# Eight result places, gathers seven tiles ahead, and a reordered first stage in a fused audio tower

### What does this kernel compute?

```python
D = dct_basis(512)                              # orthonormal, 512 x 512
h = einsum('bfh,kh->bfk', frames(pad(x)), D)    # 256 clips x 32 frames x 512

x = layernorm(layernorm(h)) * ln_g + ln_b
q_s, k_s, v_s = x @ wq + bq, x @ wk + bk, x @ wv + bv      # 8 heads of 64
q_p, k_p = x @ wqp + bqp, x @ wkp + bkp                    # 8 heads x 4 points x 3
logits = q_s.k_s / 8 - (|q_p|^2 + |k_p|^2 - 2 q_p.k_p) * pscale
h = h + softmax(logits) @ v_s @ wo + bo

z = layernorm(h)
e = sum(z[..., 0:1] > BINS, -1)                 # 0 to 7, for each row
h = h + z @ W[e]                                # W is 8 x 512 x 512
```

### Which lines change?

It has two parts. In the last stage the group of the loop becomes 16 tiles; the results get a buffer of their own with eight places (before, four places in `prob_t`), the rows are gathered into a ring of eight, and a gather runs seven tiles ahead of the store. The first tiles and the last ones take their row numbers straight from `index`, and the first store is issued ahead of the last block's scatter of row numbers. In the first stage the DCT and the weights of queries and keys are loaded ahead of the samples; gains and biases are loaded as rows and turned by TensorE; the products with the shift become weighted sums on VectorE (`weighted_sum`, over the four chunks of channels) and one product with a column of ones for each; the folds of all three weights run before the frames of block 0 are transposed; two of the four frame tiles of block 0 are folded by VectorE; and the copies of `pscale` go to GpSimd. The low parts of the scaled weights lie in the buffers of the frames.

```diff
-GROUP = 8
+GROUP = 16
 GROUPS = -(-FTILE // GROUP)
 LAST = FTILE - GROUP * (GROUPS - 1)
-EARLY = 2 * GROUP
+RING = 8
+AHEAD = RING - 1
+assert LAST <= AHEAD < GROUP
+EARLY = GROUP
...
+        w_l = (xt_l, xt_h)
+        with ExitStack() as results:
+            res = sb("expert_rows", [P, RING, C], f32, results)
...
+            sp.dma_start(raw_dt[:, :, :, :].rearrange("p a b n -> p (a b n)"), dct_in[:, 0:2 * HOP]).then_inc(dt_in_s, 16)
+            for n, w in enumerate((wq, wk)):
+                sp.dma_start(raw_s[:, n, :, :].rearrange("p (two c) n -> p two c n", two=2), by_channel(w))\
+                    .then_inc(w_in_s[n], 16)
+            sp.dma_start(dsum[:, :], dct_in[:, 4 * HOP:5 * HOP]).then_inc(dsum_in_s, 16)
...
             sp.wait_ge(xs_zero, 1)
             load_samples(0, True)
-            sp.dma_start(dsum[:, :], dct_in[:, 4 * HOP:5 * HOP]).then_inc(dsum_in_s, 16)
-            for n, w in enumerate((wq, wk)):
-                sp.dma_start(raw_s[:, n, :, :].rearrange("p (two c) n -> p two c n", two=2), by_channel(w))\
-                    .then_inc(w_in_s, 16)
+            for n, src in enumerate((bqp, bkp)):
+                sp.dma_start(bias_p[0:POINTS, n:n + 1], points_by_parity(src.rearrange("(a p) -> a p", a=1)),
+                             allow_slow_non_contiguous=True).then_inc(point_bias_in_s, 16)
+            sp.dma_start(ps_c[:, :], pscale.rearrange("(p a) -> p a", a=1),
+                         allow_slow_non_contiguous=True).then_inc(bias_in_s, 16)
             sp.dma_start(raw_dct[:, :, :, :].rearrange("p a b n -> p (a b n)"), dct_in[:, 2 * HOP:4 * HOP]).then_inc(dct_in_s, 16)
-            sp.dma_start(raw_v[:, :, :].rearrange("p (two c) n -> p two c n", two=2), by_channel(wv)).then_inc(wv_in_s, 16)
...
+            sp.dma_start(raw_v[:, :, :].rearrange("p (two c) n -> p two c n", two=2), by_channel(wv)).then_inc(wv_in_s, 16)
             load_samples(1, False)
...
-            def gather(u, k):
-                if not (isinstance(u, int) and u < GROUP):
-                    pool.wait_ge(index_now_d, u - GROUP + 2)
-                    pool.nop(nofuse=True)
+            def gather(k, ids, rows):
                 pool.indirect_dma_start(
-                    out=g[:, k, :], out_offset=None,
-                    in_=h1_dram[0:ROWS - BLOCK, :] if isinstance(u, int) and u < EARLY else h1_dram,
-                    in_offset=bass.IndirectOffsetOnAxis(ap=index_now[:, k:k + 1], axis=0))\
-                    .then_inc(g_in[k], 16)
-            def store(u, k):
-                pool.wait_ge(res_ready, u + 1)
+                    out=g[:, k, :], out_offset=None, in_=h1_dram[0:rows, :],
+                    in_offset=bass.IndirectOffsetOnAxis(ap=ids, axis=0)).then_inc(g_in[k], 16)
+            def gather_known(u):
+                if u >= RING:
+                    pool.wait_ge(res_ready, u - RING + 1)
+                pool.nop(nofuse=True)
+                gather(u % RING, index[:, u:u + 1], ROWS - BLOCK if u < EARLY else ROWS + 1)
+            def store(done, k, ids):
+                pool.wait_ge(res_ready, done)
                 pool.nop(nofuse=True)
                 pool.indirect_dma_start(
-                    out=out_rows, out_offset=bass.IndirectOffsetOnAxis(ap=index_now[:, k:k + 1], axis=0),
-                    in_=res[:, k % 4, :], in_offset=None, bounds_check=ROWS - 1, oob_is_err=False)\
-                    .then_inc(res_out[k % 4], 16)
+                    out=out_rows, out_offset=bass.IndirectOffsetOnAxis(ap=ids, axis=0),
+                    in_=res[:, k, :], in_offset=None, bounds_check=ROWS - 1, oob_is_err=False)\
+                    .then_inc(res_out[k], 16)
...
-                pool.wait_ge(index_now_d, 1)
-                pool.nop(nofuse=True)
-                for k in range(GROUP):
-                    gather(k, k)
+                pool.wait_ge(index_d[0], 1)
+                for u in range(RING):
+                    gather_known(u)
                 row_means(i, False)
                 for t in range(T):
                     deviation(i, t)
+                gather_known(RING)
+                store(1, 0, index[:, 0:1])
                 scatter_ids(i, False)
...
+            def early_tiles():
+                for u in range(1, EARLY):
+                    if u + RING < EARLY:
+                        gather_known(u + RING)
+                    store(u + 1, u % RING, index[:, u:u + 1])
+                    if u == PICK_BEHIND:
+                        pick(1, NBLOCK)
+                    if u == OTHERS_FROM:
                         for t in range(T):
                             pool.wait_ge(h1_stored[t], 16 * NBLOCK)
-                    if (k + 4 < LAST or not last) and not (isinstance(w, int) and u + 4 < GROUP):
-                        gather(u + 4, (k + 4) % GROUP)
-                    store(u, k)
-                    if isinstance(w, int) and u == PICK_BEHIND:
-                        pick(1, NBLOCK)
+                        pool.wait_ge(index_d[1], 1)
+                    for v in range(EARLY, EARLY + AHEAD):
+                        if u == OTHERS_FROM + (v - EARLY) // 2:
+                            gather_known(v)
+            def group(w):
+                for k in range(GROUP):
+                    u = GROUP * w + k
+                    ahead = (k + AHEAD) % GROUP
+                    pool.wait_ge(index_now_d, u - EARLY + 2)
+                    pool.nop(nofuse=True)
+                    gather((k + AHEAD) % RING, index_now[:, ahead:ahead + 1], ROWS + 1)
+                    store(u + 1, k % RING, index_now[:, k:k + 1])
+            def last_tiles():
+                for u in range(FTILE - LAST, FTILE):
+                    store(u + 1, u % RING, index[:, u:u + 1])
...
-            act.dma_start(ps_c[:, :], pscale.rearrange("(p a) -> p a", a=1),
-                          allow_slow_non_contiguous=True).then_inc(bias_in_s, 16)
-            for dst, src in ((gain, ln_g), (shift_c, ln_b)):
-                for two in range(2):
-                    act.dma_start(dst[:, 2 * two:2 * two + 2], src.rearrange("(c p two) -> two p c", two=2, p=P)[two, :, :],
-                                  allow_slow_non_contiguous=True).then_inc(gain_in_s, 16)
+            for n, src in enumerate((ln_g, ln_b)):
+                act.dma_start(gain_rows[2 * n:2 * n + 2, :], src.rearrange("(c n) -> c n", c=2)).then_inc(gain_in_s, 16)
             for n, w in enumerate((wqp, wkp)):
                 act.dma_start(raw_p[:, :, n * POINTS:(n + 1) * POINTS].rearrange("p (two c) n -> p two c n", two=2),
                               by_channel(w)).then_inc(wp_in_s, 16)
-            act.dma_start(raw_dt[:, :, :, :].rearrange("p a b n -> p (a b n)"), dct_in[:, 0:2 * HOP]).then_inc(dt_in_s, 16)
-            for n, src in enumerate((bqp, bkp)):
-                act.dma_start(bias_p[0:POINTS, n:n + 1], points_by_parity(src.rearrange("(a p) -> a p", a=1)),
-                              allow_slow_non_contiguous=True).then_inc(vec_in_s, 16)
-            for dst, src in ((bias_s[:, 0:PAIRS], bq), (bias_s[:, PAIRS:2 * PAIRS], bk), (v_bias[:, :], bv)):
-                act.dma_start(dst, src.rearrange("(c p) -> p c", p=P),
-                              allow_slow_non_contiguous=True).then_inc(vec_in_s, 16)
+            for n, src in enumerate((bq, bk, bv)):
+                act.dma_start(vec_rows[CC * n:CC * (n + 1), :], src.rearrange("(c p) -> c p", p=P)).then_inc(vec_in_s, 16)
...
+            for n in range(2):
+                act.wait_ge(w_in_s[n], 16)
+                for j in range(CC):
+                    weight_high(n, j)
+                for u in range(n * CC, (n + 1) * CC):
+                    folded_high(u)
+            act.wait_ge(sum_d, CC)
+            act.wait_ge(w_low, CC)
             for t in range(T):
-                square(0, t)
-            for u in range(CC):
-                folded_high(u)
-            act.wait_ge(w_in_s, 2 * 16)
-            for j in range(CC):
-                weight_high(0, j)
-            for u in range(CC, 2 * CC):
-                folded_high(u)
+                folded_high(2 * CC + t)
+                if t >= 1:
+                    square(0, t - 1)
+            square(0, T - 1)
             for t in range(T):
                 frames_high(0, t)
-            for j in range(CC):
-                weight_high(1, j)
-            for u in range(2 * CC, 3 * CC):
-                folded_high(u)
...
+            def weighted_sum(n, weight, factor):
+                dst = sum_of(n)
+                dve.tensor_scalar(dst, weight[:, 0, :], factor[:, 0:1], None, ALU.mult).then_inc(sum_d, 1)
+                for j in range(1, CC):
+                    dve.wait_ge(sum_d, CC * n + j)
+                    dve.scalar_tensor_tensor(out=dst, in0=weight[:, j, :], scalar=factor[:, j:j + 1], in1=dst,
+                                             op0=ALU.mult, op1=ALU.add).then_inc(sum_d, 1)
+            weighted_sum(0, points_w[:, :, 0:2 * POINTS], shift_c)
...
```

(206 more changed lines are left out.)

67 lines of the change are left out of this document (37 added, 30 removed).

### What did one profiled run look like?

One profiled execution on the slowest core, in us unless ns is written; L12 is line 12 of the kernel. 1 busy time (PEld: TensorE's weight loads), 2 busy tenths in 40 slices (PEclk: granted clock), 3 DMA queues, 4 the chain that ended last, 5 costly groups with the idle time before them and its releaser, 6 DMA issues.

```text
span 1380.0 us, 32123 instructions
## 1 busy us (share of the span) xinstructions
PE 1304.4 (95%) x12066; PEld 1061.7 (77%) x12067; DVE 723.4 (52%) x1677; ACT 516.4 (37%) x876; POOL 467.5 (34%) x703
## 2 busy tenths in 40 slices
PE   3799989999999999999999999999999869999997
PEld 3687777778888787878888887878787757777775
DVE  4436454647465655646474656546463765344343
ACT  3442424242424343342425243442424343333332
POOL 3111313232323322332323233232322445555554
PEclk9799999999999999999999999999999998999999
DMA  9330515060504133140504042241204554444443
GB/s 203 64 53 10 58 28 76 10 72 25 62 31 53 48 35 58 25 81 10 76 23 60 33 50 53 31 63 22 52 15 88 180 139 131 135 142 150 142 145 97
DMA packets 52051, 97.61 MB, mean 71 GB/s; under 512 B 13772, under 2 KB 14172, under 8 KB 52010
## 3 DMA queue, kind: packets, MB, share of 16 engines
q1 hardware_dynamic: 34290, 60.21, 24.4%
q0 software_dynamic: 13616, 35.89, 8.9%
q10 hardware_dynamic: 4104, 0.93, 0.6%
HBM read 50.00 MB, written 35.85 MB: 62 GB/s over the span
## 4 chain that ended last, share of the span: by engine, by line
PE 77%; DMA 9%; issue 6%; DVE 3%; ACT 1%; ACTq 1%; SPq 1%; POOL 1%; POOLq 0%; DVEq 0%
PE qk_out L1367 40%; PE row_out L1367 28%; DMA gathered<-h_rows,index_now 6%; PE scores L1485 3%; DMA k_features<-v 2%; PE scores L1521 1%; PE transposed L1521 1%; DVE prob_t L1280 1%; PE scores L1408 1%; ACT z_t_high L833 1%; PE qk_out L1385 1%; PE transposed L1385 1%; DMA out<-prob_t,index_now 1%; ACTq L666 1%; DVE z_t_low L1272 1%
## 5 line engine op out<-in xcount | busy, mean ns | idle before, releaser
L1367 PE MATMUL qk_out<-frames_t_high,wqk_high 128*128 128x512 f32 (+1 forms) x640 | 254.9, 398 | 1.4 <-DVE wqk_low L949 1.4
L1367 PE MATMUL qk_out<-frames_t_high,wqk_low 128*128 128x512 f32 (+1 forms) x640 | 252.9, 395 | 0.0
L1367 PE MATMUL qk_out<-frames_t_low,wqk_high 128*128 128x512 f32 (+1 forms) x640 | 252.1, 394 | 0.0
L1367 PE MATMUL row_out<-w_ffn_halves,z_t_high 128*128 x568 | 185.4, 408 | 20.8 <-DVE z_t_low L1272 16.6
L1367 PEld LDWEIGHTS row_out<-w_ffn_halves,z_t_high 128*128 128x128 f32 x568 | 104.2, 191 | 50.7 <-issue 31.3
L1367 PEld LDWEIGHTS qk_out<-frames_t_high,wqk_low 128*128 128x128 f32 (+1 forms) x640 | 117.2, 183 | 31.8
L1367 PEld LDWEIGHTS qk_out<-frames_t_high,wqk_high 128*128 128x128 f32 (+1 forms) x640 | 117.3, 183 | 31.5 <-DVE wqk_low L949 1.8
L1367 PEld LDWEIGHTS qk_out<-frames_t_low,wqk_high 128*128 128x128 f32 (+1 forms) x640 | 117.6, 184 | 30.9
L533 POOL TENSOR_TENSOR prob<-prob,prob_scale 128x256 f32<-128x256 f32 x64 | 39.5, 617 | 280.8 <-DVE prob_scale L1048 280.8
L826 ACT ACTIVATE prob<-gathered 128x512 f32<-128x512 f32 x71 | 57.6, 815 | 160.5 <-DMA gathered<-h_rows,index_now 160.5
L1272 DVE TENSOR_TENSOR z_t_low<-qk_out,z_t_high 128x512 fp32r<-128x512 f32 x71 | 49.0, 690 | 129.8 <-ACT z_t_high L833 129.8
(11 more groups left out here) (246 smaller groups left out, 2602.8 us busy)
## 6 DMA issues: line engine op xcount, KB each, us to landing
h_rows<-h SPq DMA_DIRECT2D x64, 258.0 KB, 2.5
samples<-in_x SPq DMA_DIRECT2D x64, 128.0 KB
w_ffn_halves<-in_L_ffn_W SPq DMA_DIRECT2D x8, 1024.0 KB, 7.5
samples<-in_x SPq DMA_DIRECT2D x64, 120.0 KB
q_features<-v SPq DMA_DIRECT2D x66, 96.0 KB
k_features<-v SPq DMA_DIRECT2D x66, 96.0 KB
gathered<-h_rows,index_now POOLq DMA_INDIRECT x71, 3.4
out<-prob_t,index_now POOLq DMA_INDIRECT x71, 2.9
```

Source lines behind the costliest of these rows:

```text
L1367: last = pe.matmul(out_ap, w, m, start=start and n == 1, stop=stop and n == 3 * len(pairs), skip_group_check=not (start and stop))
```

### How long did it take before?

| what | value |
|---|---|
| median of 3 runs | 1373.12 us (1372.94 to 1382.12) |
| the profiled execution: its own time, its span | 1381.79 us, 1380.0 us |
| TensorE busy (PE) | 1304.4 us, 95% |
| VectorE, ScalarE, GpSimd busy | 723.4, 516.4, 467.5 us |
| mean granted clock of TensorE | 0.984 |
| chain that ended last: TensorE, DMA, issue, VectorE | 77%, 9%, 6%, 3% |

### What was predicted before the run?

With TensorE busy for 95% of the span, only the two ends could gain: 22 us first stage, 12 us expert stage, 34 us from the profiled 1381.8, cut to 30 from 1373.1: 1343 us, 1326 to 1360 us 8 times in 10.

### What happened to the run time?

Faster: a run takes 3.0% less time than it did.

The changed kernel takes 1335.43 us (median of 4 runs, 1330.26 to 1337.73) against 1373.51 us for the kernel before (median of 4): 38 us less by medians. The ratio is 0.9701, with a 95% interval of 0.9665 to 0.9736; that is 41 us of 1373.5. The profiled execution has a span of 1331.8 us.

What follows compares the result with a forecast made beforehand.

Steps and rivals of the forecast that it cites:

- 22 us in the first stage: First stage: strided loads off ScalarE's queue, 8.6 us of shift products off TensorE, earlier query and key folds; about 22 us gained.
- 12 us in the expert stage: Expert stage: of 13 us of missing TensorE work in 1100 to 1200 us, 10 counted, and 2 for earlier gathers.
- a small discount: Whole kernel: measured median 8.7 us below the profiled execution, so some waits may be missing; 30 us taken, not 34.
- The later tiles are bound by TensorE already: Expert stage, tiles after the first ones: TensorE already sets their pace, so no gain was counted there.
- The wait for the first store: Expert stage: first result's store takes 9.93 us on the chain, as the fifth result lacks a place; eight places remove it.
- The features of block 0 begin at 79.9 us: First stage before the change: the start from which the gain was reckoned, to fall to some 55 to 60 us.
- The strided loads: First stage, ScalarE's queue: 6.31 us issuing one strided bias load while TensorE does under 1 us between 10 and 20 us.
- I expect them to fit beside ten feature products: Block 0, VectorE: four more weighted sums of four passes fit beside products of 2.79 us each, with a few us of waits.
- the way to the other side: VectorE's queue delays block 0 by the loads' gain, and earlier gathers collide with experts' weight loads; ends at 1378 us.

### Why the total came out near the forecast, and both its terms did not

The forecast was 1343 us with 30 us to gain, made of 22 us in the first stage, 12 us in the expert stage and a small discount. The measured gain is 38 us by medians, and it is composed the other way round. With the new first stage alone the kernel takes 1363.8 us, 12 us less than before by medians (ratio 0.9905). With the new expert stage alone it takes 1346.0 us, 30 us less (ratio 0.9777). So the first stage was put 10 us too high and the expert stage 18 us too low, and that the total came within 8 us of the forecast is luck. The main cause of the measured outcome is therefore the expert stage. Within it, it is the distance of the gathers: with eight places kept but gathers four tiles ahead in the loop, the kernel goes back to 1356.9 us, 21 us of the gain by the ratios.

**"The later tiles are bound by TensorE already": this step failed.** It was read from TensorE's busy share of 96% between 1200 and 1300 us. In the kernel before ScalarE waited for a gather on every one of the 40 tiles between 1200 and 1340 us, and TensorE hardly seemed to wait:

```profile
ACT prob L826 <- DMA gathered<-h_rows,index_now: 89.1, 40, 3.9
...
PE row_out L1367 <- DVE z_t_low L1272: 2.7, 7, 0.6
```

The chain of waits before shows the loop that set the pace, one turn for two tiles:

```profile
1244.24 0.74 DVE prob_t L1280
1244.98 0.07 DVE index_now L1286
1245.09 0.52 issue
...
1245.83 3.37 DMA gathered<-h_rows,index_now
...
1249.94 0.58 ACT z_t_high L833
...
1251.20 0.70 DVE prob_t L1280
```

A result on VectorE releases the row numbers of the tile four ahead, GpSimd issues its gather, the gather lands 3.4 us later, and ScalarE goes on. ScalarE works in order and normalises two tiles ahead of its evictions, so it stands at a late gather while the eviction of a nearer tile waits behind it. Four tiles of distance are thus two tiles of slack. A turn takes 6.96 us (1244.24 to 1251.20) for two tiles; TensorE needs 2 times 3.21 us, the pace of the changed kernel. TensorE's own record hid this: its 12 products of a tile stood at up to 3.05 us in the chain before, 2.77 after. Seven tiles ahead, ScalarE has no wait for a gather left in the loop, and TensorE takes 500 matrix instructions in 100 us instead of 455. The chain did hint at it: through the whole stage it ran over gathers, which the forecast left out of its sum. Between VectorE's results the traces show (us; the last two columns are the changed kernel with one part put back):

| results | before | changed | gathers four ahead in the loop | four result places |
|---|---|---|---|---|
| 1st to 17th | 73.5 | 60.1 | 60.3 | 63.6 |
| 17th to 65th | 169.6 | 153.8 | 169.8 | 153.8 |
| 65th to 71st | 21.3 | 18.8 | 20.8 | 18.8 |

With the gathers four tiles ahead, 18.0 of the 18.3 us that the loop and the tiles behind it had gained are gone again. That edit also puts the copy of a row number back behind a result; this order and the distance were not tested apart.

The Trainium skill says in "Trainium Kernel Development and Optimization", section Performance Expectations, that matmul busy time is a bad measure of how close a kernel is to its limit, because matmuls are pipelined, and names the busy share of weight loads as one of two good ones. This trace agrees: in that stretch matmul busy time only went from 96.0 to 100.0 us, while weight loads went from 75.8 to 82.4 us and the work done rose by 10%.

**The wait for the first store: it was there and it went, but the slow transfer stayed.** The forecast counted 10 us for VectorE's fifth result, which waited 9.93 us on the chain for the store of the first. With eight places no result waits for it. But the slowness goes with the place in the queue and not with that store: in all eight traces the first indirect transfer that GpSimd issues behind the last block's scatter of row numbers takes 8.5 to 10.0 us, against a median of 2.8 to 2.9 us for a store and 3.4 us for a gather. In the kernel before this is that store; in the changed kernel it is a gather of 9.45 us, for which ScalarE waits 5.7 us and over which the chain now runs. Why the transfer is slow there is not shown.

With four result places put back into the changed kernel VectorE waits 7.7 us once more, now its sixth result for the second store, the first behind that scatter, and the kernel takes 1343.9 us, 9 us more by ratios whose intervals nearly touch. In its trace the stage is only 3.5 us longer, since this wait runs beside ScalarE's for the gather. So there the places are worth 3.5 to 9 us; what they would have given the kernel before by themselves was not run. Of the 31.8 us that the two profiled executions differ by in this stage, 18.3 fall to the loop and the tiles behind it and 13.4 to the first 16 tiles. Of these, 3.5 are the places, and some 10 were not taken apart (the earlier gathers of the first tiles, the first store ahead of the scatter, and the difference between executions: the old stage takes 73.5 us for these tiles in one trace and 70.9 in the other).

**"The features of block 0 begin at 79.9 us": this step misread a row.** The piece at 79.90 us is the fourth feature product. The first two stand at 64.80 us, in one piece of 24 products. So the first stage had 15 us less to give than the sum assumed. What it was expected to reach, 55 to 60 us, it beat: 50.0 us in the profiled execution and 52.6 to 54.3 us in four other runs whose first stage is the same up to there, against 64.8 and 66.3 us in the two runs with the old one. The gain there is 10 to 16 us, not 22. On the chain before, three products with the shift (2.73, 3.92 and 4.70 us) stand ahead of the features, and after the change none does; what each part of the new first stage gave was not run by itself.

**The strided loads were not what held the first stage.** The forecast blamed 6.31 us of issue on ScalarE's queue, which ended at 16.26 us. But the second load of the point weights, issued at 4.22 us, took 12.7 us and landed at 16.9 us, and ScalarE began on it at 17.58 us, so by its issue the strided load cost 0.7 us at most there. After the change ScalarE is free at 8.4 us and waits 7.1 us for that load: it still lands only at 15.45 us, because the 2 MB of query and key weights put first run beside it. With these held back it took 6.72 us instead of 13.08, and the features began 3.7 us earlier, but at block 4 only 0.5 us of that was left against the same execution, and the time was the same within its interval (1334.0 us). The Trainium skill, "DMA: Bandwidth & Descriptors", section Issuing engines are not separate DMA queues, says that transfers issued by different engines run on the same 16 DMA engines and interleave; the trace agrees, with 13.08 against 6.72 us for the same 192 KB on ScalarE's queue.

**"I expect them to fit beside ten feature products": this step failed by some 3 us.** In block 0 VectorE makes the sums for values and output before it centres block 1. ScalarE, in order, waits 8.4 us for that centring, and TensorE waits 4.1 us for ScalarE's next eviction and then runs its first products at half pace (4.60 us for 12 instead of 2.79, with a mean granted clock of 0.63 between 73.89 and 78.5 us, so most of it at 1.2 GHz instead of 2.4). From its first feature to its values block 0 takes 53.3 us, 2.9 us more than the 50.4 of the kernel before, although TensorE's products for the biases are mostly gone. With one of the sums moved behind the centring the wait was 1.3 us and the stretch 48.2 us, though the time could not be told from that of the changed kernel (1332.4 us). So the way to the other side that the prediction named was real in its first half, and cost some 3 us of the 10 to 16 gained. Its second half, gathers that collide with the experts' weights, does not show: while the one slow gather of 9.45 us is under way, from 1108 to 1118 us, only the queue of the indirect transfers moves data.

What stays open: blocks 1 and 2 take 65 to 68 us instead of the steady 63.0 in every trace, with waits of 2 to 3 us in the score products for which the profile shows no cause, and by how much differs between executions. Leads of some us at block 0 shrink or grow there (11.8 us became 16.8 us in the profiled pair, 3.7 us became 0.5 us with the large loads held back, which is 5.6 to 6.2 us against three other runs with the unheld loads).

### What carries over to other kernels?

A prefetch distance counts from the point where an in-order engine takes the data, not from where TensorE does: take the work-ahead of every engine between them off it, and compare what is left with the whole turn of issue, landing and hand-over. When a chain of waits passes through a transfer in every turn of a loop, work out the turn and set it beside the work of its tiles; a TensorE that is busy for 96% can still be paced by that transfer. In a first stage look for the load that everything waits for, however small, before large ones are put in front of it; when a wait for a slow transfer is taken away, look which transfer stands in its place in the queue; and name each piece of a chain by its place in the program's order before a sum is built on its start.

### What did the runs show of the hardware?

The same 192 KB load took 13.08 to 17.39 us beside two loads of 1 MB in five executions with the same loads, and 6.72 us when these were held back; where the load landed late (15.45 to 19.75 us), the features of block 0 began late by about as much (50.02 to 54.30 us). A gather of 128 rows landed in 3.4 us at the median and a store of 128 rows in 2.8 to 2.9 us, but the first of them issued behind the scatter of row numbers in 8.5 to 10.0 us, in all eight traces.
